# Graph attention: a ring of six visit buffers, a one-word walk, a new order of the engines' steps, and the heads shared two and two between VectorE and ScalarE

### What does this kernel compute?

```python
N, E, IN_CH, H, C = (6250, 100000, 256, 4, 64)
Wh = (x @ W.T).reshape(n, H, C)
e_src = jnp.einsum('ehc,hc->eh', Wh[src], att[:, :C])
e_dst = jnp.einsum('ehc,hc->eh', Wh[dst], att[:, C:])
e = jax.nn.leaky_relu(e_src + e_dst, negative_slope=0.2)
e_max = jax.ops.segment_max(e, dst, num_segments=n)
e_exp = jnp.exp(e - e_max[dst])
denom = jax.ops.segment_sum(e_exp, dst, num_segments=n)
alpha = e_exp / (denom[dst] + 1e-16)
agg = jax.ops.segment_sum(alpha[:, :, None] * Wh[src], dst, num_segments=n)
return jax.nn.elu(agg.reshape(n, H * C))
```

### What was edited?

It alters only the attention stage and its preparation. The ring holds six visits instead of four, in every buffer and semaphore set, and the loop is unrolled by six, with its trip count computed to match. Of the walk, tile number, visit count and the flag of a new pass are packed into one word, fetched by one register load and taken apart by division and remainder. Two heads are weighed on ScalarE and two on VectorE. VectorE no longer clamps the exponents at zero (ScalarE does, with a Relu of the negated value) and no longer writes the kept maximum (ScalarE copies it). TensorE runs `nodes(p - 1)` behind `turn_runs(p)`, and both halves of `add_up(p - 2)` in one part. VectorE runs `low_z(p - 1)` behind the scan and `hit(p + 1)` ahead of `weigh`. The lists of a visit wait for the additions of six visits earlier, the gathers for the lists alone.

```diff
+RING = 6
 class Visits:
...
+        eng.reg_load(self.word, plan[0:1, WORD_ROW, 0:1])
+        self.unpack()
+
+    def unpack(self):
+        eng = self.eng
+        eng.reg_mod(self.tile, self.word, FIELD)
+        eng.reg_div(self.last, self.word, FIELD)
+        eng.reg_mod(self.left, self.last, FIELD)
+        eng.reg_div(self.last, self.last, FIELD)
...
         with eng.If_eq(self.left, 0):
+            eng.reg_add(self.chunk, self.chunk, self.last)
+            eng.reg_mul(self.last, self.last, NODE_TILES)
+            eng.reg_add(self.node, self.node, 1)
+            eng.reg_sub(self.node, self.node, self.last)
             node = eng.snap(self.node, min_val=0, max_val=NODE_TILES - 1)
-            eng.reg_load(self.more, self.plan[0:1, WRAP_ROW, bass.ds(node, 1)])
-            eng.reg_add(self.chunk, self.chunk, self.more)
-            eng.reg_load(self.node, self.plan[0:1, NEXT_ROW, bass.ds(node, 1)])
-            node = eng.snap(self.node, min_val=0, max_val=NODE_TILES - 1)
-            eng.reg_load(self.tile, self.plan[0:1, 0, bass.ds(node, 1)])
-            eng.reg_load(self.left, self.plan[0:1, COUNT_ROW[GROUP], bass.ds(node, 1)])
+            eng.reg_load(self.word, self.plan[0:1, WORD_ROW, bass.ds(node, 1)])
+            self.unpack()
...
-    BY_ACT = HEADS - 1
+    BY_ACT, FIRST = HEADS - 2, 3
...
-                if p >= AHEAD:
-                    rounds.seen(scores_turned, p - AHEAD)
-                    rounds.seen(scanned, p - AHEAD)
+                if p >= RING:
+                    rounds.seen(att_mm, p - RING)
...
             def gather(p):
-                u = p % AHEAD
-                rounds.landed(idx_in, p)
+                u = p % RING
+                rounds.landed(lists_in, p, each=2)
+                pool.sem_inc(gather_free, 1)
                 for k in range(GROUP):
-                    if p >= AHEAD and k in (0, HALF):
-                        rounds.seen(att_mm if k else half_mm, p - AHEAD)
-                    if k in (0, HALF):
-                        pool.sem_inc(gather_free, 1)
...
             def weights(p):
+                rounds.seen(over_set, p)
+                a.activation(zp, over, ACT.Relu).then_inc(zp_set[p % RING], 1)
                 rounds.seen(zp_set, p)
-                a.activation(whg[:, slot(p), :, C:GROW].rearrange("p k h c -> p k (h c)"),
-                             zp[:, slot(p, 2), :], ACT.Exp).then_inc(p_set[p % AHEAD], 1)
+                a.activation(whg[:, slot(p), :, C:GROW].rearrange("p k h c -> p k (h c)"), zp, ACT.Exp,
+                             scale=-1.0).then_inc(p_set[p % RING], 1)
...
+            def keep_z(p):
+                _, node, _ = walk.place()
+                rounds.seen(fall_set, p)
+                a.activation(e["z_max"][:, bass.ds(node, 1), :].rearrange("p o h -> p (o h)"), node_z[:, p % 2, :],
+                             ACT.Copy).then_inc(z_set[p % RING], 1)
                 walk.advance()
...
             def part(p):                      # ScalarE
                 high(p)
-                scores(p)
                 if p >= 1:
                     weights(p - 1)
-                    weigh(p - 1, 0, HALF, act_half)
+                    weigh(p - 1, 0, FIRST)
+                scores(p)
                 hit(p)
+                if p >= 1:
+                    weigh(p - 1, FIRST, GROUP)
                 high_z(p)
                 shrinks(p)
-                if p >= 1:
-                    weigh(p - 1, HALF, GROUP, act_weighed)
+                keep_z(p)
...
             def part(p):                      # TensorE
                 turn_runs(p)
+                if p >= 1:
+                    nodes(p - 1)
                 if p >= 2:
-                    add_up(p - 2, HALF, GROUP, act_weighed, att_mm)
+                    add_up(p - 2, 0, HALF)
+                node_tops(p)
                 turn_hits(p)
-                node_tops(p)
                 turn_scores(p + 1)
-                if p >= 1:
-                    add_up(p - 1, 0, HALF, act_half, half_mm)
-                nodes(p)
+                if p >= 2:
+                    add_up(p - 2, HALF, GROUP)
...
-                rounds.seen(node_high, p - 2)
-                v.tensor_tensor(node_z[:, q, :], z, zt, ALU.max).then_inc(node_set[s], 1)
-                rounds.seen(node_set, p)
-                rounds.seen(shrink_set, p - AHEAD)
+                rounds.seen(z_set, p - 1)
+                chain.step(v.tensor_tensor(node_z[:, q, :], z, zt, ALU.max))
+                rounds.seen(shrink_set, p - RING)
                 v.tensor_tensor(fall[:, s, :], z, node_z[:, q, :], ALU.subtract).then_inc(fall_set[s], 1)
-                rounds.seen(fall_set, p)
-                chain.step(v.tensor_tensor(z, z, node_z[:, q, :], ALU.max))
...
-                chain.step(v.tensor_tensor(ze, ze, edge_z[:, :, 0, :], ALU.subtract))
-                rounds.seen(p_set, p - 2)
-                v.tensor_scalar(zp[:, slot(p, 2), :], ze, 0.0, None, ALU.min).then_inc(zp_set[p % AHEAD], 1)
+                rounds.seen(zp_set, p - 1)
+                v.tensor_tensor(over, edge_z[:, :, 0, :], ze, ALU.subtract).then_inc(over_set[p % RING], 1)
...
             def part(p):                      # VectorE
                 scan(p)
+                if p >= 1:
+                    low_z(p - 1)
                 if p >= 3:
                     accumulate(p - 3)
                 mask(p)
                 if p >= 1:
                     exponents(p - 1)
                 rest(p)
+                hit(p + 1)
                 if p >= 1:
                     weigh(p - 1)
                 tops_of_nodes(p)
-                hit(p + 1)
-                low_z(p)
...
-        run_prep(nc, e, last_cols, chunk_base, score_parts, [at[0]])
+        run_prep(nc, e, last_cols, chunk_base, score_parts, presence, [at[0]])
+        e["end_phase"]()
```

More of the change, by code:

```diff
@@ L42 @@
 NO_NODE = 3.0e6
+DIV_RING = float(65536 // RING + 1)
 DIV_GROUP = float(65536 // GROUP + 1)
@@ L51 @@
 COUNT_ROW = {UNIT: 1, GROUP: 3}
-NEXT_ROW, WRAP_ROW = 5, 6
+WORD_ROW, FIELD = 5, 1 << 10
 class Chain:
@@ L127, in __init__ @@
         self.eng, self.plan = eng, plan
-        self.tile, self.node, self.chunk, self.left, self.more = [
-            eng.alloc_register(f"{name}_{n}") for n in ("tile", "node", "chunk", "left", "more")]
+        self.tile, self.node, self.chunk, self.left, self.word, self.last = [
+            eng.alloc_register(f"{name}_{n}") for n in ("tile", "node", "chunk", "left", "word", "last")]
         eng.reg_mov(self.node, 0)
         eng.reg_mov(self.chunk, 0)
-        eng.reg_load(self.tile, plan[0:1, 0, 0:1])
-        eng.reg_load(self.left, plan[0:1, COUNT_ROW[GROUP], 0:1])
+        eng.reg_load(self.word, plan[0:1, WORD_ROW, 0:1])
[6 more added lines that the diff above has]
+        eng.reg_div(self.last, self.last, FIELD)
     def place(self):
@@ L173, in seen, with landed @@
     def seen(self, sems, at, k=None):
[L174 to L180, removed]
+        sem = sems[at % self.depth] if k is None else sems[self.size * (at % self.depth) + k]
+        self.eng.wait_ge(sem, self.now[1 + at // self.depth])
+    def landed(self, sems, at, k=None, each=1):
+        sem = sems[at % self.depth] if k is None else sems[self.size * (at % self.depth) + k]
+        self.eng.wait_ge(sem, self.now[at // self.depth] * (16 * each))
 def bass_gnn_resnorm(nc, x, srcT, dstT, dst_rows, eaT, eps, ee_w1, ee_b1, ee_w2, ee_b2, w1, b1, g1T,
@@ L1028, in ps @@
             return own.enter_context(nc.psum_tensor(name, shape, dt))
-        rows = take(sums, at, [AHEAD * GROUP * TABLE])
+        rows = take(sums, at, [RING * GROUP * TABLE])
         rows_by_slot = rows.rearrange("p (t c) -> p t c", c=TABLE)
         whg = rows_by_slot.rearrange("p t (h c) -> p t h c", h=HEADS)
-        breaks = take(sums, at, [AHEAD, P])
+        breaks = take(sums, at, [RING, P])
         rel = take(sums, at, [2, GROUP])
@@ L1055, in attention @@
         absent = own.enter_context(nc.sbuf_tensor("absent", [P, P], F32R))
-        presence = own.enter_context(nc.sbuf_tensor("presence", [P, GROUP, TOP_WIDE], F32R))
-        idx = [own.enter_context(nc.sbuf_tensor(f"gidx{u}", [P, GROUP], I32)) for u in range(AHEAD)]
+        idx = [own.enter_context(nc.sbuf_tensor(f"gidx{u}", [P, GROUP], I32)) for u in range(RING)]
         ps_scores = ps("ps_scores", [P, P])
@@ L1064, in attention @@
         ps_sum = [ps(f"ps_att{i}", [P, HEADS, GROW]) for i in range(2)]
[L1066 to L1071, removed]
+        (lists_in, whg_in, hits_set, turned, hitsT_set, scores_turned, scanned, runs_turned, masked_set, high_set,
+         tops_set, top_mm, node_high, node_low, z_set, fall_set, shrink_set,
+         node_mm, over_set, zp_set, p_set, dve_weighed, act_weighed, att_mm, att_out) = [many(n) for n in (
+            "g_lists g_whg g_hits g_turned g_hitsT g_scores g_scanned g_runs g_masked g_high g_tops g_topmm "
+            "g_nodehigh g_nodelow g_z "
```

(107 more changed lines are left out.)

112 lines of the change are left out of this document (58 added, 54 removed).

### What did one profiled run look like?

The page is one execution under the profiler, slowest core; times in us unless marked ns, Lnnn a source line. Parts: engine busy times, 40 slices in busy tenths (PEclk is TensorE's granted clock), DMA queues, the critical chain, the costliest instruction groups (busy, mean ns, idle before and its releaser), DMA issues. The chain is left out here.

```text
span 4044.0 us, 79506 instructions
## 1 busy us (share of the span) xinstructions
PE 3384.0 (84%) x14943; PEld 2369.0 (59%) x14943; DVE 2499.5 (62%) x8557; ACT 1865.3 (46%) x5954; POOL 2176.7 (54%) x3145
## 2 busy tenths in 40 slices
PE   5999999999979999999999984777777777777760
PEld 4777777777755555555555553555555555555550
DVE  6666666666644555555555545767766666666666
ACT  3333333333323333333333332767766666666663
POOL 6888888888852222222222214766666666666652
PEclk9999999999989999999999996999999999989995
DMA  6555555555530000000000002333333333333333
GB/s 195 150 152 151 151 151 152 149 150 150 151 90 14 23 21 22 22 21 21 21 21 21 21 20 75 99 90 93 94 90 88 90 88 90 86 85 87 86 89 115
DMA packets 240812, 352.27 MB, mean 87 GB/s; under 512 B 77138, under 2 KB 180308, under 8 KB 240788
## 3 DMA queue, kind: packets, MB, share of 16 engines
q0 software_dynamic: 87648, 241.42, 21.4%
q1 hardware_dynamic: 153140, 110.60, 10.0%
HBM read 330.61 MB, written 21.20 MB: 87 GB/s over the span
## 5 line engine op out<-in xcount | busy, mean ns | idle before, releaser
L1118 POOL DMA_INDIRECT sums<-wh_table,gidx x960 | 934.1, 973 | 537.5 <-issue 505.5
L486 POOL DMA_INDIRECT arena<-in_x,idx x866 | 842.8, 973 | 203.6 <-issue 197.1
L1257 PE MATMUL ps_att<-sums,hits_r 128*128 128x260 f32 x1896 | 568.3, 433 | 258.6 <-ACT sums L1156 258.6
L1156 ACT ACTIVATE sums<-sums 128x64 f32<-128x64 f32 x2850 | 719.8, 336 | 6.2
L797 PE MATMUL ps<-w2s,arena 128*128 128x512 f32 x1568 | 690.8, 593 | 3.0 <-ACT arena L869 3.0
L521 ACT ACTIVATE arena<-ps_hid 128x512 f32<-128x512 f32 x433 | 259.1, 598 | 736.3 <-PE ps_hid L548 616.7
L563 PE MATMUL ps_sum<-arena 128*128 128x256 f32 x1728 | 567.7, 410 | 36.1 <-DMA arena<-in_x,idx 20.4
L645 POOL TENSOR_TENSOR arena<-arena,powers 128x1 f32<-128x1 f32 (+1 forms) x203 | 42.0, 207 | 1028.8 <-DVE arena L934 832.7
L1257 PEld LDWEIGHTS ps_att<-sums,hits_r 128*128 128x128 f32 x1896 | 353.8, 203 | 344.5 <-ACT sums L1156 295.7
L565 PE MATMUL ps_sum<-arena 128*128 128x258 f32 x1728 | 518.0, 382 | 0.0
L619 DVE TENSOR_TENSOR sums<-sums,ps_sum 128x512 f32 x432 | 297.3, 688 | 333.4 <-PE ps_sum L565 328.9
(11 more groups left out here) (201 smaller groups left out, 5319.8 us busy)
## 6 DMA issues: line engine op xcount, KB each, us to landing
arena<-in_eaT SPq DMA_DIRECT2D x868, 64.0 KB
sums<-wh_table,gidx POOLq DMA_INDIRECT x960, 2.8
arena<-in_x,idx POOLq DMA_INDIRECT x866
arena<-in_x SPq DMA_DIRECT2D x98, 128.0 KB, 2.3
wh_table<-arena SPq DMA_DIRECT2D x49, 130.0 KB
x_rows<-arena SPq DMA_DIRECT2D x49, 128.0 KB
sums<-x_rows SPq DMA_DIRECT2D x7, 896.0 KB, 6.9
out_rows<-sums SPq DMA_DIRECT2D x7, 896.0 KB, 4.9
```

What stands on the lines that cost most here:

```text
L486: g.indirect_dma_start(xg[:, UNIT * (p % AHEAD) + k, :], None, x, bass.IndirectOffsetOnAxis(ap=idx[p % AHEAD][:, k:k + 1], axis=0)).then_i ...
L1118: g.indirect_dma_start(rows_by_slot[:, GROUP * u + k, :], None, e["table"], bass.IndirectOffsetOnAxis(ap=idx[u][:, k:k + 1], axis=0)).then ...
L1156: ins = a.activation(row[:, 0:C], row[:, 0:C], ACT.Copy, scale=row[:, C:GROW])
L1257: mm = t.matmul(ps_sum[p % 2][:, :, :], hits[:, at, :], whg[:, at, :, :], start=(k == 0), stop=(k == GROUP - 1))
```

### How fast was the old version?

| what | value |
|---|---|
| median of the times | 4044.43 us |
| profiled execution, its own time | 4045.77 us |
| profiled execution, span | 4044.0 us |
| PE / PEld busy | 3384.0 us (84%) / 2369.0 us (59%) |
| DVE busy | 2499.5 us (62%) |
| ACT busy | 1865.3 us (46%) |
| POOL busy | 2176.7 us (54%) |
| granted TensorE clock, whole span | 0.951 |
| gathers of the attention stage (L1118) | 960, 973 ns each |

### What was predicted before the run?

VectorE's round, ScalarE's loop and the gathers were to bound the attention visit together at 6.7 us; 1429 us becomes 1266 plus some 5 of preparation, 158 us off. It predicted 3888 us, range 3830 to 3955.

### What happened to the run time?

The edit saved 2.5% of the run time.

| kernel | median us | ratio to the kernel before, 95% interval | spread of its runs |
|---|---|---|---|
| before | 4044.24 | 1 | 4043.84 to 4046.24 |
| after | 3942.70 | 0.9751 (0.9734 to 0.9767) | 3941.19 to 3948.41 |

The change saves 101.5 us, 2.5%. The forecast was 3888 us, a saving of 156 us.

A forecast was written before the change was run, and what follows sets the result against it.

The forecast's parts named there:

- the sum: Attention stage: 191 x 7.48 = 1429 us becomes 189 x 6.7 = 1266, plus some 5 us of preparation: 158 us off.
- the five instructions that leave ScalarE: Weighing in the attention stage: five of ScalarE's fifteen instructions go, 1.2 us a visit; two small ones come.
- 6.7 us a visit: Attention stage: expected time of a visit after the change, from 7.48, with all three limits near each other.
- VectorE's round: VectorE's work per attention visit: about 6.2 us, with the multiply grown from 0.50 to about 0.83 us.
- ScalarE's loop: Attention stage's loop through ScalarE, TensorE and VectorE, with the weighing in it: put at 6.3 us a visit.
- the gathers: GpSimd's floor in the attention stage: five times 1.27 (0.97 each, at least 0.3 between) = 6.4 us a visit.
- Three limits close together: Attention stage: VectorE round 6.2, ScalarE loop 6.3 and gathers 6.4 us lie near each other, so 6.7 us expected.
- The ring of six lets it run through: Gathers on GpSimd: the six-visit ring removes today's idling, 0.53 us each, leaving at least 0.3 us between gathers.
- The walk: Register loads at a new node tile: 0.28 us a visit before; with one load, half is kept.
- The visits: Attention stage: 191 before; 31 rounds of six give 189 after, or 195 if node tiles need over 186.
- The strongest way to the other side: Attention stage: VectorE paces at 7.4 us, divisions outcost loads, 195 visits: 1443 us, kernel about 4060; slower given 0.04.

### Why was the prediction right in direction and too large in size?

The kernel became faster as forecast, 3942.7 us, inside the range of 3830 to 3955, but 55 us above the 3888 us of the sum. The saving was 101.5 us and not 156. (The sum itself gave 158 us; the number stated was 2 us less.)

**The main cause of what was measured.** A visit of the attention stage, that is the work on five edge tiles, fell from 7.48 to 7.02 us (107 and 114 visits in the same 800 us). The gain comes from the split of the heads and the new order together, less what the longer loop body costs. The two-two split alone, in the old order, took the kernel from 4038.6 to 4047.1 us. The new order, ring and walk with three heads still on ScalarE took it to 4074.7 us, and to 3982.0 us when the pauses of the long body were taken out. So without the pauses order, ring and walk are worth 56 us, and the split on top of them another 127 us (3854.8 us), though in the old order it was worth nothing. The waits say why. In the old order with two heads each, TensorE waits for the low part of the node maxima (143.8 us in 800 us, 54.4 before), which VectorE makes behind its one-hot and its larger multiply. In the new order with three heads on ScalarE, VectorE waits for the high part, which ScalarE makes behind its weighing (102.8 us, and 3.7 us with two heads). Each half takes away the limit that spoils the other. The forecast had put the five instructions that leave ScalarE at 1.2 us a visit, in a loop that sets the pace. Taken out in the old order they gained nothing, so in the kernel before that loop was not the only one.

**The term that was off: 6.7 us a visit.** This was to be the pace when VectorE's round (6.2 us), ScalarE's loop (6.3 us) and the gathers (6.4 us) are near each other. It counted what the engines do in a visit and nothing for the way back to the start of the loop. The loop is unrolled by the ring, and with six visits VectorE's body grew from 254 to 354 instructions. Each of the 30 ways back then cost a pause of 3.5 us (with the entry 104.9 us in all, 0.56 us a visit), and about five packets of instructions were fetched a round where the kernel before fetched none. With the body shortened to 296 instructions, by clearing a counter each round rather than adding to it ahead of each wait, the long pauses and the packets went and the kernel took 3854.8 us, 82 to 88 us less. With 64 instructions added to this body that are never run, both came back and it took 3964.0 us. So the pause goes with the length of the loop's code, and not with the register work in it.

**How near the forecast came is in part luck.** Without the pauses a visit took 6.59 us, not 6.7, and the kernel 3854.8 us, 33 us below the forecast. The 6.7 us was a little high for the work in a visit and left out the way back, and the two errors partly cancel.

**Three limits close together.** For the gathers this was right, and they turned out a little dearer than forecast: 1.013 us and 0.305 us between them, 6.59 us a visit instead of 6.4. They are the pace of the kernel with the short body, 800 us holding 607 of them. Its stops were 106 us fewer (ahead of the scan 15.3 us are left of 104.9, and a second stop of 0.5 us a round, 16.1 us in all, is gone), and the time fell by only 82 to 88, as the gathers held it. In the change as made they are not the pace: they waited 58.6 us for their lists in 800 us, and 4.3 us in the kernel with the short body. "The ring of six lets it run through" did not hold there, because the lists wait for the additions of six visits earlier, and with the pauses these come later than the gathers could go on. ScalarE's loop of 6.3 us was not measured by itself.

**VectorE's round of 6.2 us.** Behind two pauses in a row the scans of the kernel after stood 42.36 us apart (2975.84 and 3018.20 us); less the 3.55 us of the pause, 6.47 us a visit. Part of the 0.3 us that was missed may be TensorE's clock behind the pause: it was granted in full ahead of it and at half for the 5 us behind it, and VectorE waited 1.0 us for the node product there, 0.17 us a visit. Between 2600 and 3400 us the granted clock was 0.91 in the kernel after and 0.93 in the one with the short body.

**The walk.** Forecast: half of 0.28 us a visit kept. Where VectorE fetches the next node tile it waited 10.4 us in 114 visits, 0.09 us; about a third was left. One register load with the four divisions and remainders cost 0.4 us at the end of a node tile, four loads 1.3.

**The visits.** Forecast 189 against 191, from 31 rounds of six. The trace has 189 scans, one a visit. Right.

**What no term held.** The gathers run ahead, and at the end three visits' worth of them belong to no visit (192 against 189; 192 against 191 before). The output stage begins only when they are through: in the kernel after the last of them ended 6.3 us behind VectorE's last step, and before it had ended ahead of that step. VectorE's first instruction of the output stage waited 15.1 us, against 2.6 us before: 12.5 us given back.

**The strongest way to the other side** was VectorE setting the pace at 7.4 us a visit with costly divisions and 195 visits. None of its three parts came: VectorE's round was 6.47 us, the end of a node tile cost 0.4 us, and there were 189 visits. What did press the time up was a fourth thing, the way back of the loop.

### What carries over to other kernels?

Deepening a ring whose loop is unrolled by its depth also lengthens the code: count the instructions of the busiest engine's loop body, look in the page for growth of the instruction queue, and in the waits for an "issue" pause that occurs as often as the loop turns; register additions ahead of waits are cheap to run and are code all the same. A shift of work between engines and a new order are worth testing as a pair. Here the shift alone lost 8.5 us in the old order and gained 127 us in the new one, each measured without the pauses. The new order with ring and walk alone lost 36 us with the long loop body and gained 56 with the short one. When a stall is gone, ask which row is full next; here it was the gathers, at five times (duration + 0.30 us).

### What did the runs show of the hardware?

The way back of a loop can cost 3.5 us on VectorE (30 times, 104.6 us), with packets of instructions moved in each round. Bodies of 254 and 296 instructions in the built program showed at most 0.5 and 0.7 us there, bodies of 354 and 362 up to 3.9 and 4.0. The Trainium skill, "Runtime: NRT & Kernel Launch", section "Instruction fetch mechanics", says that a taken branch to code outside the window that is held forces a fetch before the engine goes on; the traces agree, with 170 instruction packets in the page of the kernel after against 18 in that of the kernel before. It gives the window as 32 KiB, 512 instructions, in two pages of 16 KiB; here a body counted at 354 instructions in the built program was already too long. A limit of 512 on the body's length alone would have left no pause. No run here settles whether that comes from the place of the body against the pages: the body of 296 was moved by 64 instructions and nothing changed, and the body of 354 was not moved.

A pause on one engine also costs on another. The stretch ahead of a pause and the one behind it, in the kernel after (the stretch, its length, busy PE, PEld, DVE, ACT and POOL in us, the granted clock, and the share and GB/s of the DMA engines):

```profile
3008.80:3014.50 5.70, 4.76 (x29) 3.70 (x29) 4.73 (x19) 3.61 (x17) 4.48 (x5) 1.00 0.43 109
3018.60:3024.00 5.40, 5.33 (x18) 4.64 (x18) 3.69 (x14) 2.32 (x10) 4.05 (x5) 0.50 0.37 99
```

TensorE was idle for 5.0 us between them and its granted clock went from 1.00 to 0.50 (2.4 to 1.2 GHz); six additions that took 1.48 us before the pause took 2.80 us behind it.
